# Order within a step: ring banks before exponentials on ScalarE, last-stage work a step later on VectorE and GpSimd, weights loaded in stage one

### What is the reference?

```
xn  = layernorm(x)
q,k,v = xn @ Wq.T + bq, ...                 # 8 heads of 32
k_e = k[src] + e ; v_e = v[src] + e          # e = edge_attr @ We.T
ex  = exp(alpha - segment_max(alpha)[dst])   # alpha = q[dst].k_e / sqrt(32)
out = segment_sum(v_e * ex / segment_sum(ex)[dst], dst)
h   = beta*x_r + (1-beta)*out                # beta = sigmoid([out, x_r, out-x_r] @ Wbeta.T)
y   = layernorm(xn + h)                      # x_r = xn @ Wskip.T + bskip
m   = layernorm(y + gelu(y @ W1.T + b1) @ W2.T + b2)
x1  = x + m
result = x1 + ffn(layernorm(x1))             # a shared MLP of three layers and the two best of four expert MLPs
```

### What does the change do?

Stage one: at the end of pieces 1 to 4, ScalarE issues a quarter of the 26 weight DMAs each (7, 7, 6 and 6). They are gone from the start of stage two.

ScalarE, each step: `z_rows`, `ea_out`, `ft_out` 1 now come first, then the exponentials, then `ft_out` 2 and the rest. The emptying of `r1` moves from the end of step 5 to step 6, behind `z_rows`. `exp_z` moves to the end of step 3. `hidden s1` moves from step 4 to 5. In step 6 an activation of one column with Gelu (into a new tile `spare`) stands ahead of `gelus`, and one with Exp at the end of the step.

VectorE: `moments(2, tb)` from behind `pt_out` in step 1 to ahead of it in step 2; `gate_sum` and `rows_of_m` from behind it in step 2 to ahead of it in step 3; `after_attention` from the end of step 3 to that of 4; `rows_of_y` from the end of 4 to that of 5, ahead of `combine` 2; `gates_ranked` from the end of step 6, and `add_bias` from that of 5, to ahead of `pt_out` in 7.

GpSimd: `root` 1 from step 0 (behind three gathers) to the start of step 1; `root` 2 from step 2 (behind three) to step 3 (behind one); `root` 0 from step 4 (behind three) to the start of step 6.

TensorE: `s1` from step 4 to 5; the transposes of y (`r1`) from the end of step 5 to step 6, between `z_part` and `ea_rows`.

```diff
 # stage one, ScalarE, end of piece i
+                            if 1 <= i < 5:
+                                for dst, src in weights3[i - 1::4]:
+                                    act.dma_start(dst, src).then_inc(w3_landed, 16)
...
-                extra = {0: ["g3b", "r0"], 3: ["r2"], 4: ["g3a", "gl", "s1"], 5: ["e1"], 6: ["s2"], 7: ["e2"]}
-                late = {5: ["r1"]}
+                extra = {0: ["g3b", "r0"], 3: ["r2"], 4: ["g3a", "gl"], 5: ["s1", "e1"], 6: ["s2"], 7: ["e2"]}
+                first = {6: ["r1"]}
...
 # GpSimd
-                                    gather(j + GA, range(3))
-                                    if j == 0:
+                                    if j == 1:
                                         root(it, 1, 1)
-                                    if j == 2:
+                                    if j == 6:
+                                        root(it, 0, 3)
+                                    gather(j + GA, range(1))
+                                    if j == 3:
                                         root(it, 2, 2)
-                                    if j == 4:
-                                        root(it, 0, 3)
-                                    gather(j + GA, range(3, T))
+                                    gather(j + GA, range(1, T))
...
 # VectorE, ahead of pt_out
                                     if j == 2:
+                                        moments(2, tb)
                                         divide_by_sum()
+                                    if j == 3:
+                                        gate_sum()
+                                        rows_of_m(it)
...
+                                    if j == 7:
+                                        gates_ranked(it)
+                                        add_bias()
                                     pt_out(it * GB + (j + 2))
 # ... and behind it
-                                    if j == 1:
-                                        moments(2, tb)
                                     if j == 2:
                                         skip_less_out(it)
-                                        gate_sum()
-                                        rows_of_m(it)
                                     if j == 3:
                                         combine(it, it, 1)
+                                    if j == 4:
                                         after_attention(it)
-                                    if j == 4:
+                                    if j == 5:
                                         rows_of_y(it)
-                                    if j == 5:
                                         combine(it, it, 2)
-                                        add_bias()
-                                    if j == 6:
-                                        gates_ranked(it)
...
 # ScalarE, ahead of the loop
-                        for dst, src in weights3:
-                            act.dma_start(dst, src).then_inc(w3_landed, 16)
...
 # ScalarE, step j
-                                    weights((j + 2) % GB, it * GB + (j + 3))
+                                    z_rows(j, it * GB + (GB + j + 1))
                                     if j == 6:
-                                        exp_gates(it, 0)
-                                    z_rows(j, it * GB + (GB + j + 1))
+                                        turned(it, 1)
...
                                     ft_out(j + 3, 1, RING0 + k, rb + (k + 1))
+                                    weights((j + 2) % GB, it * GB + (j + 3))
                                     if j == 6:
+                                        exp_gates(it, 0)
+                                        act.activation(spare[:, :], half[:, :], ACT.Gelu)
                                         gelus(it, "w1a", 0)
...
                                     ft_out(j + 4, 0, RING0 + k, rb + (k + 1))
-                                    if j == 5:
-                                        turned(it, 1)
+                                    if j == 3:
+                                        exp_z(it)
+                                    if j == 6:
+                                        act.activation(spare[:, :], half[:, :], ACT.Exp)
...
 # TensorE, step j
                                     z.then_inc(slot_free, 1)
+                                    if j == 6:
+                                        rows_of_y(it)
+                                        pe.wait_ge(ring_emptied, rb + (k - 1))
                                     ea_rows((j + 1) % SLOTS, RING0 + k)
...
+                                    if j == 5:
                                         shared_first(it)
-                                    if j == 5:
                                         experts_first(it)
...
                                     ft(s4, 0, RING0 + k)
-                                    if j == 5:
-                                        rows_of_y(it)
```

More of the change, by code:

```diff
@@ L637, in build @@
                 half = sbt(s2, "half", [P, 1])
+                spare = sbt(s2, "spare", [P, 1])
                 za = sbt(s2, "za", [P, 2])
@@ L659, in build @@
                 assert GB == 2 * SLOTS and len(PAIRS) == KB == 3 and KH == 8 and KD == 2
-                extra = {0: ["g3b", "r0"], 3: ["r2"], 4: ["g3a", "gl", "s1"], 5: ["e1"], 6: ["s2"], 7: ["e2"]}
-                late = {5: ["r1"]}
+                extra = {0: ["g3b", "r0"], 3: ["r2"], 4: ["g3a", "gl"], 5: ["s1", "e1"], 6: ["s2"], 7: ["e2"]}
+                first = {6: ["r1"]}
                 names = []
                 for j in range(GB):
-                    names += [("ea", j), ("ft1", j), ("ft2", j)] + extra.get(j, []) + [("ft0", j)] + late.get(j, [])
+                    names += first.get(j, []) + [("ea", j), ("ft1", j), ("ft2", j)] + extra.get(j, []) + [("ft0", j)]
                 RB = len(names)
@@ L1301, in _ @@
                         act.wait_ge(w3_landed, 16 * len(weights3))
+                        act.wait_ge(half_set, 1)
                         longest, loop = long_loop(act)
@@ L1316, in _ @@
                                     ft_out(j + 3, 1, RING0 + k, rb + (k + 1))
+                                    weights((j + 2) % GB, it * GB + (j + 3))
                                     if j == 6:
+                                        exp_gates(it, 0)
+                                        act.activation(spare[:, :], half[:, :], ACT.Gelu)
                                         gelus(it, "w1a", 0)
-                                    if j == 3:
-                                        exp_z(it)
                                     k = ring_at["ft2", j]
@@ L1607, in _ @@
                                     k = ring_at["ea", j]
-                                    pe.wait_ge(ring_emptied, rb + max(attributes + 1, k - 1))
+                                    pe.wait_ge(ring_emptied, rb + max(attributes + 1, k - 1 - (j == 6)))
                                     pe.wait_ge(pt_emptied, it * GB + (j + 1))
@@ L1613, in _ @@
                                     z.then_inc(slot_free, 1)
+                                    if j == 6:
+                                        rows_of_y(it)
+                                        pe.wait_ge(ring_emptied, rb + (k - 1))
+                                        pe.sem_inc(pe_turns, 1)
                                     ea_rows((j + 1) % SLOTS, RING0 + k)
```

### What did one profiled run look like?

One profiled execution on the slowest core, in us unless ns is written; L12 is line 12 of the kernel. 1 busy time (PEld: TensorE's weight loads), 2 busy tenths in 40 slices (PEclk: granted clock), 3 DMA queues, 4 the chain that ended last, 5 costly groups with the idle time before them and its releaser, 6 DMA issues.

```text
span 3492.4 us, 98782 instructions
## 1 busy us (share of the span) xinstructions
PE 3095.8 (89%) x30664; PEld 2258.8 (65%) x30664; DVE 2086.0 (60%) x6273; ACT 1614.0 (46%) x4403; POOL 2073.2 (59%) x2259
## 2 busy tenths in 40 slices
PE   7948998998998998998989989989989989989986
PEld 3426666666666666666666666666666666666665
DVE  6435566566566566565565665665665665665664
ACT  2214544544544544545444445445445445445442
POOL 3156566566566566566566566566566666665660
PEclk9969999999999999999999999999999999999997
DMA  6577667667667677677677677677677676676670
GB/s 218 180 222 207 193 184 211 198 190 211 192 198 210 186 205 211 182 208 209 184 207 211 181 207 211 181 208 209 183 207 205 185 209 199 191 210 192 200 209 31
DMA packets 359659, 684.06 MB, mean 196 GB/s; under 512 B 110069, under 2 KB 223584, under 8 KB 359634
## 3 DMA queue, kind: packets, MB, share of 16 engines
q0 software_dynamic: 159424, 522.25, 50.2%
q1 hardware_dynamic: 193998, 156.52, 15.7%
q10 hardware_dynamic: 6212, 5.00, 0.5%
HBM read 644.11 MB, written 39.38 MB: 196 GB/s over the span
## 4 chain that ended last, share of the span: by engine, by line
DVE 36%; PE 29%; issue 15%; ACT 11%; ACTq 2%; DVEq 2%; POOL 0%; POOLq 0%; PEldq 0%
PE pX L1458 9%; PE ring L1458 8%; DVE nmx L903 5%; PE ring L1393 3%; PE pPT L1414 3%; DVE accb L1067 3%; ACT FT L1215 3%; DVE st L957 2%; ACT F L1227 2%; ACT L1269 2%; PE ring L1383 2%; PE pZ L1424 1%; ACT Pw L1221 1%; DVE mb L965 1%; ACTq L1283 1%
## 5 line engine op out<-in xcount | busy, mean ns | idle before, releaser
L827 POOL DMA_INDIRECT F<-kv_rows,srci x1990 | 1948.8, 979 | 695.3 <-issue 609.4
L1393 PE MATMUL ring<-ident,F 128*128 128x128 f32 x3954 | 684.2, 289 | 247.9 <-ACT F L1227 212.6
L1215 ACT ACTIVATE FT<-ring 128x512 f32<-128x512 f32 (+1 forms) x1186 | 629.0, 531 | 207.5 <-PE ring L1393 198.7
L1221 ACT ACTIVATE Pw<-pS,nMn 128x384 f32<-128x384 f32 x394 | 228.7, 581 | 1058.5 <-DVE nMn L904 1058.5
L909 DVE COPY PT<-pPT 128x384 f32<-128x384 f32 x393 | 218.8, 557 | 795.9 <-PE pPT L1414 756.0
L1393 PEld LDWEIGHTS ring<-ident,F 128*128 128x128 f32 x3954 | 464.0, 146 | 354.3 <-ACT F L1227 268.7
L1424 PE MATMUL pZ<-F,PT 128*32 128x192 f32 x9408 | 457.3, 327 | 1.9
L836 POOL TENSOR_TENSOR rstd<-var,half 128x1 f32<-128x1 f32 x152 | 86.5, 569 | 621.6 <-DVE var L960 606.4
L1424 PEld LDWEIGHTS pZ<-F,PT 128*32 128x32 f32 x9408 | 307.5, 109 | 174.6 <-ACT FT L1215 48.1
L1403 PE MATMUL pS<-FT,qh 128*32 128x320 f32 x3152 | 296.2, 448 | 6.9 <-issue 6.9
L1408 PE MATMUL pS<-F,G 80*32 80x320 f32 x3152 | 287.0, 435 | 0.0
(11 more groups left out here) (205 smaller groups left out, 4523.0 us busy)
## 6 DMA issues: line engine op xcount, KB each, us to landing
F<-in_edge_attrT SPq DMA_DIRECT2D x792, 80.0 KB
F<-kv_rows,srci POOLq DMA_INDIRECT x1990
F<-in_dst SPq DMA_DIRECT2D x792, 20.0 KB
raw<-in_src SPq DMA_DIRECT2D x808, 1.2 KB
kv_rows<-kvs SPq DMA_DIRECT2D x6, 1792.0 KB, 6.7
u_rows<-U SPq DMA_DIRECT2D x50, 132.0 KB
xb<-in_x SPq DMA_DIRECT2D x51, 128.0 KB
out_dram<-accb SPq DMA_DIRECT2D x51, 128.0 KB
```

The source lines that it names most:

```text
L827: pool.indirect_dma_start(out=F[s][:, t, DE:FP], out_offset=None, in_=kv_d, in_offset=bass.IndirectOffsetOnAxis(ap=idx, axis=0),).then_inc ...
L1215: act.activation(FT[j % 2][:, :, t0 * P:t1 * P], ring[n % 2][:, 0:KD * w].rearrange("p (k e) -> p k e", e=w), ACT.Copy).then_inc(ring_empt ...
L1221: act.activation(Pw[j % 2][:, :], pS[:, 0:SW], ACT.Exp, bias=nMn[:, j:j + 1], accum_out=lsum[:, j:j + 1]).then_inc(p_done, 1)
L1393: m = pe.transpose(ring[n % 2][:, k * w + (t - t0) * P:k * w + (t - t0 + 1) * P], F[j][:, t, KAT + k * QW:KAT + k * QW + P], ident[:, :])
```

### What were the times without the change?

| | us |
|---|---|
| median of 3 executions | 3511.55 (3511.13 to 3512.78) |
| the profiled execution's own time | 3495.41 |
| its span, first to last instruction | 3492.4 |
| stage one, up to the last store's wait | 0 to 174.8 |
| first `scores` of the loop of stage two | 238.69 |
| first `scores` of the last of the 49 blocks | 3358.69 |

### Faster or slower?

Faster: a run takes 8.1% less time than it did.

The changed kernel takes 3221.74 us (median of 8 runs, 3219.25 to 3225.69), the kernel before 3506.54 in the runs beside it: a ratio of 0.919, interval 0.918 to 0.920. The profiled execution took 3223.25, its span is 3221.5, so 270.9 less than the span before.

| stretch | before | after | change | forecast |
|---|---|---|---|---|
| stage one, to the first gather | 175.52 | 200.03 | +24.5 | +11 |
| first gather to the loop's first `scores` | 63.17 | 37.27 | -25.9 | -26 |
| 48 blocks | 3120.0 | 2855.7 | -264.3 | 48 x -5.9 = -283 |
| last block and what follows | 133.7 | 128.5 | -5.2 | -5.9 |

A forecast was written before the change was run, and what follows sets the result against it. TensorE, 89% busy, was taken as bound, stalled by ScalarE's `ea_out` queued behind exponentials awaiting VectorE's late maximum. Blocks -289, start -26 and stage one +11 gave -304 us: 3208 from 3511.55, range 3160 to 3338.

The forecast's parts named there:

- Step 4: Step 4 of each block: TensorE's 2.41 us wait and 1.75 of slow clock go, `s1` (1.09) moves out: -5.25 us.
- Step 7: Step 7 of each block: with `gates_ranked` no longer ahead of the maximum, the 1.15 us wait goes: -1.3 us.
- Step 3: Step 3 of each block: the 0.85 us wait goes, a new 0.5 wait for m comes: net -0.5 us.
- Step 6: Step 6 of each block: later `gelus` lengthen TensorE's wait ahead of `w1b` from 0.72 to about 1.2: net +0.9 us.
- Step 5: Step 5 of each block: `s1` adds 1.09 us, y's transposes and the wait ahead of them go: +0.25 us.
- Start: Start of stage two: without the 26 weight issues ScalarE is free earlier, first `scores` at 212, not 238.69: -26 us.
- Stage one: Stage one: ScalarE's weight issues cost 6 us, longer issues and starts of edge groups 5: +11 us, bounds 0 to +38.
- the sign of being wrong: In stage one: a loss of over 25 us would show the prediction wrong.
- Rival A: Step 6: TensorE's wait drops the clock, costing 1.75 us per block, 3294 us in all; chance 0.24.
- B: Each block: the wait only moves, `p_done` holding up the next `scores`; half the gain goes, 3353 us; chance 0.10.
- C: Step 6: slowed gathers make GpSimd's `root` 0 and y late, margin 2 us; slower, 3686 us; chance 0.08.
- D: Steps 6 and 7: ScalarE stands still another 1.28 us after each table load; 3405 us; chance 0.02.

### Why the prediction held, and where it was off

The forecast was 3208 (3160 to 3338); the time is 3221.74. On the profiled execution it was 304 less, and 271 came. That the median is only 14 us off where the sum is 33 off is in part luck: the prediction added 16 us, as the median of before stood that much above its profiled execution, and the changed kernel's stands 1.5 below its own.

- *Step 4*, -5.25: exact to 0.01 in the sum. The wait, the slow clock behind it and `s1` went, and of new waits only one of 0.25 came. That each term was right is not shown: the order alone, with `s1` still there, gave 3.77 where the wait and the clock add up to 4.16, as TensorE then waits 0.44 for `ft_out` ahead of the gates' products.
- *Step 7*, -1.12 for -1.3: the size is near, but the edit named for it is not what does it. The reason given was that `gates_ranked` no longer stands ahead of the maximum. Under ScalarE's new order that move does nothing: without it, but with the two activations, the step takes 9.37; with it, but without them, 10.29, as with the order alone. Only under the old order is moving the maximum enough (9.53, with both activations). What the new order needs is the activation with Exp. The prediction set that load at nothing, "beside `pt`, `ft0` and the next `scores`", which holds, but didn't name its price without that place: 0.91 per block.
- *Step 3*, -0.23 for -0.5: the new wait for m came as named, at 0.82 in place of 0.5. That wait could have been left out: with m where it was, the order alone brings the step to 5.67, and with m ahead of `gate_sum` it takes 5.68.
- *Step 6*, +1.10 for +0.9; the wait for the Gelu ones 1.40 for 1.2. The forecast put `gelus` at 6.35 after the step's start; they are at 6.64.
- *Step 5*, -0.04 for +0.25; *step 0*, -0.16, and *step 1*, +0.33, for none: VectorE's row of work in step 0 that ends in `pt_out` now makes TensorE wait 0.20 in step 1; the rest of both came with the order alone, and its cause stays open. Together the blocks gain 5.5 each (264.3 / 48) and not 5.9, 19 us less over the loop.
- *Start*, -25.9 for -26.
- *Stage one*, +24.5 for +11: the largest miss for its size, 13 us. The term was mis-sized twice. 26 issues took 23.3 us in all, 0.89 each, where 0.50 was taken; the four waits for `qs` are 14.0 together, and the wait for the starts of the edge groups grew from 4.07 to 6.26, for which and for longer issues 5 us had been added. And the clock behind such waits wasn't counted: the trace has 27.3 us of stage one at 1.2 GHz, 13.65 before, which at half speed is 6.8 us. These make 23.0 of the 24.5. The bounds 0 to +38 held it, and the sign of being wrong, 25 us, was just not reached.
- *Rival A* did not come: 1.40 us leaves the clock at 1.00. It was near: at 2.13 it falls in most blocks. *B* fell by the order alone, where VectorE's order is that of before and no wait for `p_done` shows. *C*'s margin was 3.3 us in place of 2 (`root` 0 ends at 1109.72, VectorE asks at 1113.05), and moving it shows the price. *D*: 0.02 us lie between the end of the load and the next activation. By the drain that the Trainium skill ("ScalarE: Activation LUTs", What ACT_TABLE_LOAD costs) counts besides the load it would be, as an estimate, 1.38 more; no such time shows here, and the trace decides.

What the runs add to the prediction: it explained the gain edit by edit as if each move were needed. ScalarE's order with the two one-column activations, of which the Gelu one gained nothing where it was taken out, brings as much as the whole.

### What carries over to other kernels?

When an engine in strict order does both urgent and patient work, put what others wait for first: here banks that TensorE needs at once ahead of exponentials that it needs only for the next step's `scores`. Making the late input earlier, by itself, only moved the stall to other steps (50 of 285 us). Try that order alone before moving work on other engines, then ask of each moved piece who waits for it: m behind a sum that nobody asked for yet cost 51 us, and long DMA issues belong on a queue whose engine has nothing else to deliver.

### What was not expected of the hardware?

- An automatic table load ran as soon as the instruction ahead of it was through, though the product that its activation waits for was still running on TensorE (load from 1249.37, product until 1249.85 in the kernel without the one-column activations). So a wait ahead of the activation hides the load, and when an edit removes that wait the load appears.
- In stage one the issue of a weight DMA took 0.33 to 2.22 us on ScalarE and 0.37 to 1.74 on SyncE; the first of the 26 ahead of the loop took 0.50.
- Idle time of 1.38 us ahead of `w1b` left the granted clock at 1.00, 2.17 brought it to 0.87 over the step.
